# A graph layer with a symmetric adjacency: three more shells in two pieces, and new orders for four engines

**Profiler page.** The page is one execution under the profiler, slowest core; times in us unless marked ns, Lnnn a source line. Parts: engine busy times, 40 slices in busy tenths (PEclk is TensorE's granted clock), DMA queues, the critical chain, the costliest instruction groups (busy, mean ns, idle before and its releaser), DMA issues.

```text
span 401.5 us, 7011 instructions
## 1 busy us (share of the span) xinstructions
PE 394.0 (98%) x2601; PEld 212.6 (53%) x2601; DVE 162.1 (40%) x569; ACT 137.1 (34%) x328; POOL 108.7 (27%) x122
## 2 busy tenths in 40 slices
PE   7899999999999999999999999999999999999996
PEld 7776676545444444444444444444444444444454
DVE  1899999732057004610165004700363005600002
ACT  1898998587113110311113111301122111311121
POOL 1022246535044200451045102431045104420011
PEclk9999999999999999999999999999999999999999
DMA  8999999911500150014001130014001210010001
GB/s 246 338 324 342 338 246 211 202 23 55 157 0 28 52 132 0 28 53 128 5 16 38 48 109 0 26 52 131 0 26 52 80 52 0 28 52 28 26 26 54
DMA packets 66938, 37.64 MB, mean 94 GB/s; under 512 B 16481, under 2 KB 65121, under 8 KB 66913
## 3 DMA queue, kind: packets, MB, share of 16 engines
q1 hardware_dynamic: 66912, 37.30, 34.6%
HBM read 25.23 MB, written 8.39 MB: 84 GB/s over the span
## 4 chain that ended last, share of the span: by engine, by line
PE 95%; DMA 1%; DVE 1%; ACT 1%; SPq 0%; issue 0%; DVEq 0%
PE acc L1319 27%; PE acc L1320 27%; PE acc L1321 27%; PE tp L1289 3%; PE acc L1435 3%; PE tp L1302 2%; PE tp L1328 2%; PE tp L1327 2%; PE tp L1326 2%; PE tp L1312 1%; DMA x<-in_x_dram 1%; ACT stage L1003 1%; DVE stage L584 0%; DVE mat L644 0%; ACT mat L1077 0%
## 5 line engine op out<-in xcount | busy, mean ns | idle before, releaser
L1319 PE MATMUL acc<-mat,g 128*128 128x512 f16 x496 | 188.0, 379 | 0.2 <-DVE g L672 0.2
L1321 PE MATMUL acc<-mat,g 128*128 128x512 f16 x496 | 188.0, 379 | 0.0
L1320 PE MATMUL acc<-mat,g 128*128 128x512 f16 x496 | 188.0, 379 | 0.0
L715 DVE SCALAR_TENSOR_TENSOR stage<-stage,acc 128x512 f16<-128x512 f16 x31 | 21.2, 684 | 182.3 <-ACT stage L1091 182.3
L1321 PEld LDWEIGHTS acc<-mat,g 128*128 128x128 f16 x496 | 48.5, 98 | 58.5
L1224 ACT ACTIVATE stage<-tp,y_out 128x128 f32<-128x128 f32 x124 | 35.4, 369 | 119.8 <-PE tp L1328 117.3
L1319 PEld LDWEIGHTS acc<-mat,g 128*128 128x128 f16 x496 | 48.5, 98 | 52.1 <-issue 0.5
L1320 PEld LDWEIGHTS acc<-mat,g 128*128 128x128 f16 x496 | 48.5, 98 | 51.1
L1091 ACT ACTIVATE stage<-acc 128x512 f16<-128x512 f32 x31 | 18.5, 597 | 103.8 <-PE acc L1321 103.8
L534 POOL TENSOR_TENSOR stage<-stage 128x512 f32<-128x512 f32 x15 | 18.9, 1263 | 50.2 <-ACT stage L1224 50.2
L540 POOL TENSOR_SCALAR veps<-mv 128x16 f32<-128x16 f32 x6 | 1.6, 260 | 112.4 <-DVE mv L922 112.4
(11 more groups left out here) (84 smaller groups left out, 354.1 us busy)
## 6 DMA issues: line engine op xcount, KB each, us to landing
out_dram<-stage SPq DMA_DIRECT2D x31, 256.0 KB, 2.3
stage<-in_x_dram SPq DMA_DIRECT2D x8, 512.0 KB, 5.1
mat<-in_adj_dram SPq DMA_DIRECT2D x13, 256.0 KB, 7.4
x<-in_x_dram SPq DMA_DIRECT2D x6, 512.0 KB, 4.8
mat<-in_adj_dram SPq DMA_DIRECT2D x11, 192.0 KB, 7.3
stage<-in_adj_dram SPq DMA_DIRECT2D x3, 512.0 KB, 5.8
stage<-in_adj_dram SPq DMA_DIRECT2D x1, 960.0 KB, 7.2
stage<-in_adj_dram SPq DMA_DIRECT2D x1, 896.0 KB, 9.6
```

The lines of the kernel that those rows point to most:

```text
L715: nc.vector.scalar_tensor_tensor(out=u16[:, j % 2, 1], in0=u16[:, j % 2, 0], scalar=U_DOWN, in1=acc[:, j, :], op0=ALU.mult, op1=ALU.subtra ...
L1319: nc.tensor.matmul(acc[:, j, :], g[:, par, m, 0, :], blocks(m, a, b, 0), start=(m == 0), stop=False)
L1320: nc.tensor.matmul(acc[:, j, :], g[:, par, m, 1, :], blocks(m, a, b, 0), start=False, stop=False)
L1321: return nc.tensor.matmul(acc[:, j, :], g[:, par, m, 2, :], blocks(m, a, b, 1), start=False, stop=(m == NB - 1))
```

**Starting point.**

| | before |
|---|---|
| median of 3 runs | 403.61 us |
| profiled execution | 403.37 us |
| span of the profile | 401.5 us |
| PE busy | 394.0 us (98%) |
| DVE busy | 162.1 us (40%) |
| ACT busy | 137.1 us (34%) |
| POOL busy | 108.7 us (27%) |
| granted TensorE clock | 1.00 |
| fillers, matmuls on the identity (W and V) | 104 and 25 |

**Task.**

```python
# x: (8, 2048, 128) f32; adj: (2048, 2048) f32; W: (128, 128) f32
h = maximum(layernorm(x), 0.0)
HW = einsum('bnf,fo->bno', h, W)
A = relu((adj + adj.T) * 0.5)
D = sum(A, axis=1)
d = where(D > 0, D ** -0.5, 0.0)
L = eye(N) - d[:, None] * A * d[None, :]
out = x + relu(einsum('nm,bmo->bno', L, HW))
```

**Modification.** SPLIT goes from 5 to 8: shells 5, 6 and 7 get relu, hi and lo in two pieces, their products may start with the first piece, and their degree adds two partial row sums, as with shells 0 to 4. The lists of all four engines are put in a new order; the loads keep theirs. The fillers go from 104 in W and 25 in V to 40 in W and 79 in V. The diff, cut:

```diff
-    SPLIT = 5
+    SPLIT = 8
...
         PE_ORDER = (
-            "W40 T0.0 T0.1 W20 T0.2 T0.3 T0.4 W32 T1.0 W6 T1.1 W6 P0.0 T1.2 P0.1 T1.3 P0.2 C0 M0.0 M0.1 "
-            "V8 T2.0 M1.0 T2.1 P0.3 T2.2 T2.3 V8 C1 M1.1 V7 T3.0 V2 M2.0 T3.1 P1.0 P1.1 T3.2 T3.3 P1.2 "
-            "C2 P1.3 M2.1 P2.0 T4.0 P2.1 T4.1 P2.2 P2.3 T4.2 C3 M3.0 T5.0 P3.0 P3.1 T5.1 M3.1 P3.2 T5.2 "
-            "C4 P3.3 T6.0 M4.0 T6.1 T6.2 P4.0 P4.1 P4.2 T7.0 P4.3 T7.1 C5 T7.2 P5.0 P5.1 P5.2 P5.3 M5.0 "
-            "M6.0 T8.0 C6 T8.1 C7 M7.0 T9.0 T9.1 P6.0 P6.1 P6.2 T10.0 P6.3 T10.1 C8 T11.0 P7.0 P7.1 "
-            "T11.1 P7.2 T12.0 C9 P7.3 M8.0 P8.0 P8.1 T13.0 M8.1 P8.2 C10 T14.0 P8.3 P9.0 P9.1 C11 P9.2 "
-            "M9.0 P9.3 M9.1 C12 P10.0 P10.1 M10.0 P10.2 P10.3 T15.0 C13 M10.1 M11.0 P11.0 P11.1 P11.2 "
-            "M12.0 P11.3 P12.0 P12.1 C14 P12.2 P12.3 M13.0 P13.0 P13.1 M14.0 P13.2 P13.3 P14.0 P14.1 "
-            "P14.2 P14.3 P15.0 P15.1 P15.2 P15.3 "
+            "W40 T0.0 T0.1 V22 T0.2 T0.3 T0.4 V29 M0.0 V11 T1.0 V5 T1.1 M0.1 T1.2 P0.0 T1.3 P0.1 C0 "
+            "P0.2 P0.3 M1.0 T2.0 V5 T2.1 V5 T2.2 T2.3 P1.0 M1.1 P1.1 C1 V2 T3.0 P1.2 P1.3 T3.1 T3.2 "
+            "T3.3 M2.0 C2 P2.0 P2.1 P2.2 T4.0 T4.1 M2.1 P2.3 T4.2 C3 M3.0 M3.1 T5.0 T5.1 P3.0 P3.1 P3.2 "
+            "T5.2 C4 P3.3 M4.0 T6.0 M5.0 T6.1 T6.2 P4.0 P4.1 P4.2 T7.0 C5 T7.1 T7.2 P4.3 P5.0 P5.1 P5.2 "
+            "P5.3 C6 T8.0 P6.0 T8.1 P6.1 M6.0 P6.2 T9.0 T9.1 P6.3 P7.0 P7.1 C7 T10.0 T10.1 M7.0 P7.2 "
+            "T11.0 P7.3 C8 C9 T11.1 T12.0 M8.0 P8.0 P8.1 P8.2 P8.3 M8.1 C10 M9.0 T13.0 P9.0 P9.1 P9.2 "
+            "P9.3 C11 P10.0 C12 T14.0 M9.1 P10.1 M10.0 P10.2 C13 M10.1 P10.3 M11.0 M12.0 T15.0 P11.0 "
+            "P11.1 P11.2 M13.0 P11.3 P12.0 P12.1 P12.2 P12.3 C14 P13.0 M14.0 P13.1 P13.2 P13.3 P14.0 "
+            "P14.1 P14.2 P14.3 P15.0 P15.1 P15.2 P15.3 "
         ).split()
...
             sums(0, 0)
+            sums(0, 1)
             statistics_0(0)
             aggregate_0(0)
-            sums(0, 1)
-            shifts_0(0)
             sums(0, 2)
             sums(0, 3)
             sums(0, 4)
...
             degree(0)
             positive(0)
             diagonal(0)
+            shifts_0(0)
+            lo_half(0, 8, NB)
+            sums(1, 0)
             diagonal_lo(0)
-            sums(1, 0)
             g_lo0(0)
             sums(1, 1)
-            lo_half(0, 8, NB)
-            sums(1, 2)
-            sums(1, 3)
-            lo_half(1, 2, 9)
             statistics_0(1)
             statistics_0(2)
+            statistics_0(3)
+            sums(1, 2)
+            aggregate_0(1)
+            sums(1, 3)
             add_colsums(0)
+            lo_half(1, 2, 9)
...
-            lo_half(5, 6, NB)
+            lo_half(5, 6, 13)
...
+            lo_half(5, 13, NB)
...
-            relu(5)
-            hi_half(5, 6, NB)
+            relu_first(5)
+            hi_half(5, 6, 13)
+            diagonal_hi(4)
+            relu_rest(5)
...
+            hi_half(5, 13, NB)
```

More of the change, by code:

```diff
@@ L484, in _ @@
             variances(1)
+            gains_0(1)
             roots(1)
-            gains_0(1)
             g_neg0(1)
@@ L490, in _ @@
             roots(3)
+            variances(2)
             g_neg0(3)
-            variances(2)
             gains_0(2)
@@ L498, in _ @@
             roots(6)
+            g_neg0(6)
+            roots(7)
             variances(3)
-            g_neg0(6)
+            g_neg0(7)
             gains_0(3)
-            roots(7)
             roots(8)
-            g_neg0(7)
             g_neg0(8)
@@ L509, in _ @@
             g_neg0(10)
-            roots(11)
             variances(4)
             gains_0(4)
+            roots(11)
             g_neg0(11)
             roots(12)
+            roots(13)
             g_neg0(12)
-            roots(13)
             roots(14)
+            g_neg0(13)
+            g_neg0(14)
             variances_1()
-            g_neg0(13)
             roots_1()
             roots(15)
-            g_neg0(14)
             scales()
@@ L730, in _ @@
             diagonal(0)
+            shifts_0(0)
+            lo_half(0, 8, NB)
+            sums(1, 0)
             diagonal_lo(0)
-            sums(1, 0)
             g_lo0(0)
             sums(1, 1)
-            lo_half(0, 8, NB)
-            sums(1, 2)
-            sums(1, 3)
-            lo_half(1, 2, 9)
             statistics_0(1)
             statistics_0(2)
+            statistics_0(3)
+            sums(1, 2)
+            aggregate_0(1)
+            sums(1, 3)
             add_colsums(0)
+            lo_half(1, 2, 9)
             degree(1)
-            statistics_0(3)
             positive(1)
-            aggregate_0(1)
+            shifts_0(1)
             diagonal(1)
+            diagonal_lo(1)
             sums(2, 0)
             sums(2, 1)
+            g_lo0(1)
             lo_half(1, 9, NB)
-            diagonal_lo(1)
-            shifts_0(1)
             sums(2, 2)
             sums(2, 3)
+            lo_half(2, 3, 10)
             add_colsums(1)
-            lo_half(2, 3, 10)
             degree(2)
             positive(2)
-            g_lo0(1)
             sums(3, 0)
+            diagonal(2)
+            lo_half(2, 10, NB)
             sums(3, 1)
-            lo_half(2, 10, NB)
-            diagonal(2)
+            g_lo0(2)
+            diagonal_lo(2)
             statistics_0(4)
+            statistics_0(5)
+            statistics_0(6)
+            add_colsums(2)
             sums(3, 2)
             sums(3, 3)
[L766 to L769, removed]
+            statistics_0(7)
             lo_half(3, 4, 11)
             degree(3)
-            statistics_0(6)
             positive(3)
             sums(4, 0)
+            sums(4, 1)
             diagonal(3)
-            statistics_0(7)
-            sums(4, 1)
             lo_half(3, 11, NB)
-            diagonal_lo(3)
             aggregate_0(2)
@@ L782, in _ @@
             sums(4, 2)
+            add_colsums(3)
             lo_half(4, 5, 12)
+            diagonal_lo(3)
             sums(5, 0)
+            sums(5, 1)
+            lo_half(4, 12, NB)
+            degree(4)
             shifts_0(2)
-            add_colsums(3)
-            degree(4)
-            lo_half(4, 12, NB)
             positive(4)
+            statistics_0(8)
             diagonal(4)
-            sums(5, 1)
+            statistics_0(9)
             sums(5, 2)
+            lo_half(5, 6, 13)
+            diagonal_lo(4)
             add_colsums(4)
-            diagonal_lo(4)
-            statistics_0(8)
             g_lo0(4)
-            statistics_0(9)
             sums(6, 0)
@@ L800, in _ @@
             positive(5)
+            diagonal(5)
             sums(6, 1)
-            diagonal(5)
+            lo_half(5, 13, NB)
             sums(6, 2)
-            lo_half(5, 6, NB)
+            g_lo0(5)
             sums(7, 0)
+            add_colsums(5)
             diagonal_lo(5)
-            g_lo0(5)
+            degree(6)
+            positive(6)
             sums(7, 1)
-            add_colsums(5)
-            sums(7, 2)
[L811 to L821, removed]
+            lo_half(6, 7, 14)
+            statistics_0(10)
+            diagonal(6)
+            lo_half(6, 14, NB)
+            statistics_0(11)
+            sums(7, 2)
             diagonal_lo(6)
             g_lo0(6)
+            add_colsums(6)
             degree(7)
+            positive(7)
+            aggregate_0(3)
+            diagonal(7)
+            sums(8, 0)
+            sums(8, 1)
+            g_lo0(7)
+            lo_half(7, 8, 15)
+            diagonal_lo(7)
             sums(9, 0)
+            sums(9, 1)
+            shifts_0(3)
+            lo_half(7, 15, NB)
+            lo_half(8, 9, NB)
             add_colsums(7)
-            positive(7)
-            sums(9, 1)
             degree(8)
-            diagonal(7)
-            shifts_0(3)
             positive(8)
-            lo_half(8, 9, NB)
-            diagonal_lo(7)
-            g_lo0(7)
             sums(10, 0)
             sums(10, 1)
+            lo_half(9, 10, NB)
+            sums(11, 0)
             diagonal(8)
+            g_lo0(8)
             add_colsums(8)
-            lo_half(9, 10, NB)
+            add_colsums(9)
             diagonal_lo(8)
-            sums(11, 0)
+            statistics_0(12)
             sums(11, 1)
-            statistics_0(12)
-            add_colsums(9)
             degree(9)
+            statistics_0(13)
+            positive(9)
+            statistics_0(14)
             degree(10)
-            g_lo0(8)
-            positive(9)
-            statistics_0(13)
+            diagonal(9)
             lo_half(10, 11, NB)
@@ L853, in _ @@
             sums(12, 0)
-            diagonal(9)
+            statistics_0(15)
             diagonal(10)
+            diagonal_lo(9)
+            g_lo0(9)
             sums(13, 0)
-            statistics_0(14)
-            g_lo0(9)
-            diagonal_lo(9)
+            add_colsums(10)
+            diagonal_lo(10)
+            degree(11)
```

(141 more changed lines are left out.)

**Estimate beforehand.** TensorE was taken to set the time. Early part 0.6 plus fewer fillers 0.7 less returning waits 0.2 gave 1.1 us off 403.6: 402.5 us predicted, range 401.2 to 404.2.

**After the run.** About level: a run takes 0.37% more time than it did.

| | before | after |
|---|---|---|
| median | 403.22 us (8 runs, 402.90 to 403.74) | 404.48 us (8 runs, 404.28 to 406.11) |
| span of the profile | 401.5 us | 402.4 us |
| PE busy | 394.0 us | 394.1 us |
| DVE, ACT busy | 162.1, 137.1 us | 162.9, 138.9 us |
| fillers | 129 | 119 |

The ratio is 1.0037, 95% interval 1.0028 to 1.0046. The forecast was 402.5 us, within 401.2 to 404.2.

What follows compares the result with a forecast made beforehand.

Steps and rivals of the forecast that it cites:

- TensorE sets the time, so filler and idle time taken out is time gained.: From 25 us on TensorE has no idle time and sets the time; what counts is filler and idle time left.
- a sign of it: The profile rows from 25 us on, read as VectorE being next fullest engine, at 4.83 of 5 us.
- The early part, 0.6 us gained.: Before the first product: 1.3 us of work moved ahead, product about 0.65 us later, net gain 0.6 us.
- The fillers behind it: Behind the first product: fillers fall from 25 (1.4 us) to 12 (0.65 us), gaining 0.7 us if no waits replace them.
- I expect 0.2 to 0.3 us back as waits.: Around shells 1 to 3, waits for loads or VectorE take back 0.2 to 0.3 us, as products are scarce.
- The split alone should be worth nothing.: Splitting relu, hi and lo of shells 5 to 7 shortens a latency nobody waits for: worth nothing alone.
- The way to the other side: VectorE limits shells 2 to 6, TensorE waits 1 to 2 us at M and C entries: about 404.8 us; slower 0.17.
- its two reasons: VectorE, full between 25 and 35 us, gets extra instructions and a later start into shell 1.

**Why the prediction was wrong.**

**The main cause, as measured.** The change costs 1.26 us (403.22 to 404.48). In the profiled executions it is 0.91 us, and by the starts of TensorE's matmuls there is 1.49 us more idle time and ten fillers, 0.56 us, fewer, so that the first product with W is 0.94 us late. All of that arises before the column sums of shell 4. TensorE's new list reaches the column sums of shells 2 and 3 and the second mirror of shell 3 before VectorE and ScalarE have made what they need or freed their PSUM bank, and waits 0.64, 0.96 and 0.46 us there, where before no wait was over 0.16 us. Products, which could have stood in front of these waits, had been put earlier.

That this is a matter of places in the lists is shown for the largest wait: with VectorE's second sum of row 3 ahead of shell 2's second lo half, four statistics later, and the transposes of shells 3 and 4 sooner in TensorE's list, the wait of 0.96 us became 0.13 and the column sums of shell 3 began 0.92 us sooner. The kernel still took 404.21 us against 403.26. The four statistics, 0.87 us of VectorE, now stood in front of shell 4's third sum and shell 3's diagonal, which came no sooner than in the changed kernel (the sum at 36.31 us against 36.33), and TensorE waited 0.50 and 0.49 us for them in turn. So this run moves the loss and doesn't measure what the one wait costs. With the copy of shell 2's mirror and shell 3's diagonal put forward too, and the statistics spread farther back, the waits of 0.96 and 0.46 us were 0.14 and nothing, and TensorE had the second group of shell 5's transposes done 1.38 us sooner than in the changed kernel, which is more than the change had lost. It then waited 3.06 us for a product's operand from GpSimd, whose list hadn't been changed along, and the kernel took 406.38 us. So the order of the lists is shown to make these two waits; the one ahead of shell 2's column sums stayed at 0.56 us in both runs. That an order exists that keeps the gain to the end isn't shown.

**"TensorE sets the time, so filler and idle time taken out is time gained."** This step failed. TensorE did show hardly any idle time before (0.64 us from 25 to 40 us), but it wasn't ahead of the other engines. VectorE in the kernel before:

```profile
34.63 0.82 DVE L644 SCALAR_TENSOR_TENSOR mat<-mat,stage 128x640 f16<-128x640 f16 x1
```

Shell 3's last lo piece ended at 35.45, and its column sums began at 35.50 on TensorE. The two ran in step, with 0.05 us between them. The forecast's own rows had a sign of it that was misread: they were taken to show VectorE, at 4.83 of 5 us, as the next fullest engine from 25 to 30 us, but ScalarE stands there with 5.00, and VectorE with 5.00 from 30 to 35 us. In the changed kernel the lo piece came 0.44 us later (VectorE, then ScalarE):

```profile
29.39 0.68 DVE L584 TENSOR_TENSOR stage<-stage,tp 128x512 f32<-128x512 f32 x1
...
35.07 0.82 DVE L644 SCALAR_TENSOR_TENSOR mat<-mat,stage 128x640 f16<-128x640 f16 x1
...
30.11 1.06 ACT L1006 ACTIVATE stage<-stage 128x1024 f32<-128x1024 f32 x1 [0.86 <-DVE stage L584]
```

and the column sums began at 35.94. Row 3's second sum is late here, and ScalarE's relu waits 0.86 us for it; before, relu began at 28.75. TensorE had been 0.43 us of work ahead at the column sums of shell 2 (a product of 0.65 us more, 0.22 us later). That lead bought nothing: to the column sums of shell 3 it needed 5.72 us for a product less than it had done in 5.50 us before.

**The early part, 0.6 us gained.** The pieces were right: the mirror transposes fill the old hole, and the first product, forecast at 16.1, began at 16.08, with 1.3 us more work behind it and 0.64 us later. The fillers behind it went from 25 to 12, 0.7 us, as counted.

**"I expect 0.2 to 0.3 us back as waits."** This is the term of the sum that was mis-sized. Behind the first product the idle time grew from 2.39 to 4.73 us, by 2.3 us: 1.0 of it up to the column sums of shell 2, 0.9 up to those of shell 3, and 0.5 up to those of shell 4. With 0.7 us of early gain (1.32 less 0.64) and 0.7 us of fillers that gives the 0.9 us by which TensorE is late. The term stood in the sum without a working, though VectorE's new list could have been checked, line by line, against what it waits for: the statistics of x blocks 1 to 3, ahead of a sum that was ready, waited 1.07 us for a load. That one wait explains less than half of the lateness. With it removed the trace moved up by 0.43 us, and the time came to 404.30 us.

**"The split alone should be worth nothing."** Wrong too. In the old lists, with adjacent pieces, it cost 1.1 us (404.26 against 403.17): between its two relu pieces ScalarE makes the first hi piece, 0.95 us, so that the whole row sum comes later, although its first part comes sooner, and VectorE waits 1.04 us for it. The split shortened the way to the first piece and lengthened the way to what needs both. The new lists do hide this, with 0.04 us idle from 45 to 50 us against 1.33 with the split alone. They start relu of shell 5 at 39.64 us rather than 41.26. That this earlier start is what pushes shells 3 and 4 back, so that the change pays for its split ahead of shell 4's column sums, is an argument that fits both traces, and not shown.

**The way to the other side** was named in the prediction, with a chance of 0.17: VectorE becomes the limit for shells 2 to 6, TensorE waits in its fixed order at mirror and column-sum entries, 404.8 us. The place and kind of the waits came out so, for shells 2 to 4, and the time was 404.48 us. Of its two reasons one is in the traces, a later start into shell 1 (its relu begins at 16.65 us against 16.01). The other isn't: extra instructions were to fill VectorE, but from 25 to 40 us it was busy 14.5 us in both kernels. What changed is what its list waits for and in which order it works.

**What stays open.** Whether the new lists can be mended ahead of shell 4's column sums without losing what they do for shells 5 to 7. Two kernels with the old lists joined to the new took 405.50 and 407.94 us, since the lists didn't meet (2.1 to 2.4 us of waiting ahead of the mirror transposes of shell 5). The new lists with shells 5 to 7 in one piece weren't run, so what the new order costs without the split isn't measured. And two of the changed kernel's eight executions took 405.46 and 406.11 us at a full clock, which no kept trace explains.

**What to carry to other kernels.**

An engine without idle time can still be in step with another rather than ahead of it: compare the end of what it waits for with its start (here 0.05 us) before counting removed filler as gain. With several in-order lists, independent work such as products is the buffer, and in these traces spending it early went with a wait at a later handover. When work is moved out of the way of one handover, look which handover it now stands in front of (here 0.87 us of statistics). Change all lists that meet at a point together, and count for a split when its last piece is done, not only its first.

**What the runs showed of the hardware.**

Short waits in a row were followed by a lower granted clock in some executions, though none was long. With the statistics of x blocks 4 to 7 moved behind shell 3's last lo piece, TensorE was idle 0.96, 0.46 and 0.49 us ahead of shell 3's column sums, its second mirror and shell 5's transposes, within 34.6 to 37.8 us. After that the profile has (busy by stretch, then TensorE's timeline):

```profile
36.00:42.00 6.00, 5.30 (x44) 2.88 (x42) 5.72 (x21) 4.96 (x11) 2.02 (x4) 0.72 1.09 347
...
40.03 0.63 PE L1330 MATMUL acc<-mat,g 128*128 128x512 f16 x1
40.46 0.63 PE L1328 MATMUL acc<-mat,g 128*128 128x512 f16 x1
40.88 0.63 PE L1329 MATMUL acc<-mat,g 128*128 128x512 f16 x1
```

The matmuls of the products start 0.43 us apart, not 0.216: the lower of the two levels, 1.2 for 2.4 GHz, at a granted clock of 0.72 over the stretch. The Trainium skill, "TensorE: Matmul & The Clock Gate", section "Wait — 56ns, not 53.3ns?", gives 426.7 and 215.7 ns between starts of 512 columns at the two levels; the trace agrees. From 38.5 to 42.0 us the starts lie 1.5 us farther apart than at the full clock, 1.3 us of it in row 3's products. Three of this kernel's four executions had a mean clock of 0.995 and took 405.91 to 406.45 us, and the fourth, at 0.999, took 404.87 us.

The same waits don't always do it. With the second sum of shell 3 put earlier besides, TensorE waited 0.87, 0.46, 0.49 and 0.49 us within 35.1 to 39.6 us, and the profile shows 1.00 from 36 to 42 us; five of the six executions had a mean of 0.999 or 1.0, one 0.995. Even behind the wait of 3.06 us, in the kernel with shells 3 and 4 put forward, the clock stayed at 1.00 in the profile: three of its six executions had 1.0 and took 405.45 to 405.70 us, three had 0.995 or 0.996 and took 407.06 to 408.38 us. So where TensorE waits, the same kernel can take 1.4 us or more longer in some executions, which a count of idle time doesn't show. Whether fillers in front of a handover would prevent it was not tried. The measured change itself had a clock of 0.998 to 1.0 in all eight executions.
